# Projecting q, k and v one step ahead, and moving the cross values' copy to ScalarE, in a pipelined decoder layer

## The chip, the cores and the metric

The kernel runs on one core of a Trainium2 chip. The metric is the device time of one launch in microseconds (us). The core has five engines with a queue each: TensorE (PE, matmuls; PEld are its weight loads), VectorE (DVE), ScalarE (ACT), GpSimd (POOL) and SyncE (SP, which here only issues DMAs). Each engine takes its own instructions in program order, and semaphores order the engines among each other.

## The reference

One decoder layer with post-norm, for 16 tiles of 128 rows, 256 features, 16 heads of 16:

```python
# self attention: softmax over the 16 heads of a token, not over the sequence
q = (x @ wq.T).reshape(b, s, H, HD); k = ...; v = ...
q, k = apply_rope(q, inv_freq), apply_rope(k, inv_freq)   # (as given)
scores = einsum('bshd,bstd->bsht', q, k) / sqrt(HD)        # per token: heads x heads
attn = einsum('bsht,bstd->bshd', softmax(scores), v).reshape(b, s, D) @ wo.T
x = layernorm(x + attn)
# cross attention: softmax over the context rows, scores clipped to +-50, masked
q = x @ Wq.T + bq; k = ctx @ Wk.T + bk; v = ctx @ Wv.T + bv
probs = softmax(clip(where(mask, q k^T / 4, -10000), -50, 50))
delta = rs * ((probs @ v) @ Wo.T + bo)
x = layernorm(x + layernorm(delta) * gamma + beta)
# top-2 of 8 experts, silu(gate) * up, down projection
x = layernorm(x + moe(x))
return x
```

## The kernel before

The 16 tiles run through a software pipeline of `STEPS` = 22 steps. In step j, `tiles(j)` gives the tile of each stage: tP = j (projection of q, k, v and the regrouping of q and k), tQ = j-1 (attention scores and their exponentials), tA = j-2 (weights times values), tB = j-3 (output projection, first norm, keys and values of the cross attention, its queries), tC = j-4 (cross scores and exponentials), tD = j-5 (cross output and second norm), tF = j-6 (router, scatter of the rows to the experts). After the steps come the experts' blocks and the last norm.

Each engine has its own `step(j)`, an order written by hand. Steps 6 to 15 hold all stages.

The self attention works on another layout than the projection, so each tile makes a round trip through DRAM. PE projects (lines 428 to 437, operands xT_hi and xT_lo); ACT copies q and k out of PSUM (line 741) and DVE copies v (line 1000) into `qkv`, which the profile calls arena. SP stores it to d_qkv (line 355) and loads it back regrouped (line 361). POOL copies q and k into `qk_g` (line 892), PE transposes them (line 560), and DVE writes kTs and qTs (lines 1067, 1069), which the next step's scores use.

x^T of a tile is loaded by SP (line 358) and split by POOL into a high and a low part (lines 876, 878), which the projection multiplies separately.

Behind line 560 stand on PE, in this order: keys and values of the cross attention (lines 570, 573), a transposition of the attention output (line 583), the router's running count (lines 591, 592), the cross scores (line 602), the cross output (lines 615 to 617), the queries (line 634), and then the next step's projection, scores (lines 443, 449), and so on to line 548, the second form of the attention scores, after which ACT takes the exponentials (line 730, four of them; the norm's x1 at line 776 stands between the second and the third).

POOL also computes three reciprocal roots by power: rstd1 (line 898), rstdx (line 912) and rstd2 (line 915), adds x1b (line 901) and x2s (line 887), and scatters rows (line 906). DVE's clips of the cross exponentials are line 995, its routing lines 1010 to 1050, the mean and variance for rstd1 lines 1056 to 1064 (nm), and the copy of the cross values line 1097.

Of the kernel before, what the change touches and what calls it, by code (L numbers as in the profile page):

```python
# [10 lines left out]
ALU = mybir.AluOpType  # L11
# [37 lines left out]
def decoder_layer(nc, x, xT, ctxT, mask, wqkv, wo, wq2, wk2, wv2, wo2, bq, bk, bv, bo, gamma,  # L49
                  beta, rscale, router, wgu, wd, out):  # L50
    es = ExitStack()
    with es:
# [264 lines left out]
        def tiles(j):  # L317

            return [j - k if 0 <= j - k < B else None for k in range(7)]
# [13 lines left out]
        def _(sp):  # L333
# [13 lines left out]
            def step(j):  # L347
                tP, tQ, tA, tB, tC, tD, tF = tiles(j)
                if tP is not None:
                    if tP == 0:  # L350
                        sp.wait_ge(c_fill, 2)
                    sp.wait_ge(qk_out, tP + 1)
                    sp.wait_ge(v_out, tP + 1)
                    hold(sp, g_loaded, 16 * tP)
                    sp.dma_start(d_qkv.rearrange("h n w -> n h w"), qkv).then_inc(qkv_stored, 16)
                    if tP + 1 < B:
                        sp.wait_ge(xT_split, 2 * tP + 2)
                        sp.dma_start(xT_in[:], xT[tP + 1]).then_inc(xT_loaded, 16)
                    sp.wait_ge(qkv_stored, 16 * tP + 16)
                    hold(sp, avs_done, tP - 2)  # L360
                    sp.dma_start(qkv_g[tP % 3],
                                 d_qkv.rearrange("h (t g) w -> (h t) g w", g=NG)).then_inc(g_loaded, 16)
# [19 lines left out]
            for j in range(STEPS):  # L382
                step(j)
# [31 lines left out]
        def _(pe):  # L415
# [6 lines left out]
            def step(j):  # L422
                tP, tQ, tA, tB, tC, tD, tF = tiles(j)
                if tP is not None:
                    pe.wait_ge(xT_split, 2 * tP + 2)
                    hold(pe, v2_out, count(j, 3))
                    hold(pe, qk_out, tP)
                    for c in range(KC):
                        ins = split_matmul(X[2][:], xT_hi[:, c], xT_lo[:, c], wqkv_hi[:, c, 0:2 * D],
                                           wqkv_lo[:, c, 0:2 * D], c)  # L430
                    ins.then_inc(qk_done, 1)
                    hold(pe, qTs_out, tP)
                    hold(pe, lnx_step, 3 * count(j, 5))
                    for c in range(KC):
                        ins = split_matmul(X[3][:, 0:D], xT_hi[:, c], xT_lo[:, c], wqkv_hi[:, c, 2 * D:3 * D],
                                           wqkv_lo[:, c, 2 * D:3 * D], c)
                    ins.then_inc(v_done, 1)
# [35 lines left out]
                if tA is not None:  # L473
                    pe.wait_ge(p_exped, NB * tA + NB)
                    if tP is not None:
                        pe.wait_ge(v_out, tP + 1)
                    else:
                        pe.wait_ge(lnx_step, 3 * count(j, 5))
# [24 lines left out]
                if tD is not None:  # L503
                    pe.wait_ge(cuT_out, tD + 1)
                    if tP is not None:
                        pe.wait_ge(qk_out, tP + 1)
# [46 lines left out]
                if tP is not None:  # L553
# [3 lines left out]
                    else:  # L557
                        pe.wait_ge(v_out, tP + 1)
# [3 lines left out]
                if tB is not None:  # L562
# [3 lines left out]
                    else:  # L566
                        pe.wait_ge(qk_out, tP + 1)
# [72 lines left out]
            pe.wait_ge(wqkv_lod, 1)  # L640
            step(0)
# [67 lines left out]
        def _(act):  # L709
# [6 lines left out]
            def step(j):  # L716
                tP, tQ, tA, tB, tC, tD, tF = tiles(j)
# [20 lines left out]
                if tP is not None:  # L738
                    act.wait_ge(qk_done, tP + 1)
                    hold(act, qkv_stored, 16 * tP)  # L740
# [39 lines left out]
                if tB is not None:  # L780
# [5 lines left out]
                    ins.then_inc(kT_out, 1)  # L786
                if tC is not None:
# [26 lines left out]
            act.wait_ge(c_par, 1)  # L814
            step(0)
# [43 lines left out]
        def _(pool):  # L859
# [20 lines left out]
            def step(j):  # L880
                tP, tQ, tA, tB, tC, tD, tF = tiles(j)
                if tP is not None and tP + 1 < B:
                    split_x(tP + 1)
                if tF is not None:
                    pool.wait_ge(x2_done, tF + 1)
                    hold(pool, scattered[tF % 2], 32 * (tF // 2))
                    nc.gpsimd.tensor_tensor(x2s[tF % 2][:, 0:D + 1], x2[:, tF, 0:D + 1], second[:],  # L887
                                            ALU.add).then_inc(x2s_done, 1)
                if tP is not None:
# [4 lines left out]
                                          ).then_inc(qk_rowed, 1)  # L894
                if tB is not None:
# [52 lines left out]
            for j in range(4):  # L948
# [39 lines left out]
        def _(dve):  # L988
            def step(j):
                tP, tQ, tA, tB, tC, tD, tF = tiles(j)  # L990
# [6 lines left out]
                if tP is not None:  # L997
                    dve.wait_ge(v_done, tP + 1)
                    hold(dve, qkv_stored, 16 * tP)
# [158 lines left out]
            nc.vector.tensor_copy(unlike_r[:], unlike[:]).then_inc(c_corr, 1)  # L1158
            step(0)
# [159 lines left out]
```

## Time and profile before

| | us |
|---|---|
| median of 3 runs | 531.77 |
| lowest and highest | 531.25, 535.81 |
| the profiled execution | 540.13 |
| its span | 538.4 |
| PE busy in the span | 382.9 (71%) |
| DVE busy | 307.3 (57%) |
| ACT busy | 235.4 (44%) |
| POOL busy | 190.3 (35%) |

The span is the time from the first to the last instruction of the profiled execution. The busy time of an engine is the sum of its instructions; a part of it can lie beside work of other engines. Where an engine is idle, the profile names what ended the wait (the releaser). A granted clock of 1.00 is TensorE's upper level (2.4 GHz), 0.50 its lower (1.2 GHz), and a value between is a mean over a stretch with both.

### The profile page before, as it was taken

Reading aid. Unit: us, or ns where it says so; the run is one execution under the profiler, and the core shown is the slowest. Engines: PE = TensorE matmul, PEld = TensorE weight load, DVE = VectorE, ACT = ScalarE, POOL = GpSimd, SP = SyncE. Lnnn points to the kernel's source line nnn. Section 1 sums busy time; section 2 is a strip of 40 time slices with the busy share of each in tenths; the row PEclk is TensorE's granted clock in tenths of the full one; section 3 lists DMA queues with packets and bytes.
Section 4 is the critical chain, followed back from the end, with each engine's and each line's share of the span. In section 5 each row is a group of like instructions: output and inputs, shape, how many; then the busy total and the mean of one; then the engine's idle time right before and its main releaser. Section 6 shows DMA issues by size and latency. Waiting matters only on the chain.

```text
span 538.4 us, 11636 instructions
## 1 busy us (share of the span) xinstructions
PE 382.9 (71%) x3714; PEld 304.2 (57%) x3714; DVE 307.3 (57%) x1045; ACT 235.4 (44%) x573; POOL 190.3 (35%) x293
## 2 busy tenths in 40 slices
PE   2266787889897688978978988777661399999000
PEld 2155566768676466766766866555441278777000
DVE  4234433586783637848667577556444167766383
ACT  2012235456455345555545555676211144444144
POOL 5111101223233133242233323365532046666463
PEclk9977898998897979989989799988555599999555
DMA  8333433442443833434335232220001345452553
GB/s 215 98 89 88 119 81 78 118 100 61 111 98 84 297 89 99 101 90 109 71 98 128 51 108 40 51 60 22 20 20 60 100 109 151 145 150 87 185 173 117
DMA packets 97050, 54.81 MB, mean 102 GB/s; under 512 B 71006, under 2 KB 91871, under 8 KB 96736
## 3 DMA queue, kind: packets, MB, share of 16 engines
q1 hardware_dynamic: 93584, 45.61, 32.8%
q0 software_dynamic: 3408, 8.46, 4.3%
q8 instruction: 32, 0.52, 0.4%
q14 instruction: 26, 0.21, 0.2%
HBM read 31.82 MB, written 23.15 MB: 102 GB/s over the span
## 4 chain that ended last, share of the span: by engine, by line
issue 28%; PE 22%; DMA 19%; POOL 17%; DVE 6%; ACT 4%; SPq 3%; POOLq 0%; ACTq 0%
DMA xT_in<-xT_dram 10%; POOL d_rows L906 4%; PE SS L418 3%; PE X L705 3%; DMA d_qkv<-arena 3%; DMA arena<-d_qkv 2%; POOL rstd L915 2%; POOL x2s L887 2%; PE SS L419 2%; PE SS L420 2%; PE SS L681 2%; POOL rstdx L912 2%; POOL x1b L901 2%; POOL rstd L898 1%; POOL qk_g L892 1%
## 5 line engine op out<-in xcount | busy, mean ns | idle before, releaser
L876 POOL CAST xT_hi<-xT_in 128x256 fp32r<-128x256 f32 x16 | 6.4, 398 | 130.5 <-DMA xT_in<-xT_dram 130.5
L973 POOL DMA_INDIRECT d_y<-y_sb,dest x39 | 38.1, 978 | 27.6 <-POOL dest L968 18.4
L730 ACT ACTIVATE arena<-SS 128x512 f32<-128x512 f32 x64 | 34.2, 589 | 28.6 <-PE SS L548 28.6
L560 PE MATMUL X<-ident,qk_g 128*128 128x128 f32 x64 | 15.0, 376 | 42.3 <-POOL qk_g L892 42.3
L1006 DVE TENSOR_REDUCE m_pad<-SS 128x4 f32<-128x512 f32 x64 | 39.7, 682 | 6.0 <-PE SS L449 6.0
L723 ACT ACTIVATE ex<-SS 128x512 f32<-128x512 f32 x64 | 34.6, 598 | 17.5 <-PE SS L602 17.5
L560 PEld LDWEIGHTS X<-ident,qk_g 128*128 128x128 f32 x64 | 9.5, 185 | 48.9 <-POOL qk_g L892 48.9
L906 POOL DMA_INDIRECT d_rows<-x,pos_i x16 | 17.0, 1060 | 55.0 <-DVE pos_i L1092 54.7
L1067 DVE COPY kTs<-X 128x256 f32<-128x256 f32 x16 | 6.8, 425 | 50.3 <-PE X L560 50.3
L418 PE MATMUL X<-wqkv_hi,xT_hi 128*128 128x512 f32 (+1 forms) x64 | 25.4, 397 | 10.5 <-DVE wqkv_lo L1130 9.7
L462 PE MATMUL X<-ex,v2w 128*32 128x128 f32 x512 | 20.1, 289 | 10.9 <-DVE ex L995 10.9
L418 PE MATMUL SS<-wgu_hi,xbT_hi 128*128 x78 | 26.7, 342 | 1.6 <-issue 0.8
L995 DVE TENSOR_SCALAR ex<-ex,ex_top 128x512 f32<-128x512 f32 x64 | 26.8, 480 | 1.0 <-ACT ex L723 1.0
L681 PE MATMUL SS<-ident,xb 128*128 128x128 f32 x78 | 16.0, 289 | 15.9 <-DMA xb<-d_rows 15.9
L711 ACT ACTIVATE xbT_hi<-SS 128x256 fp32r<-128x256 f32 x39 | 15.0, 385 | 26.6 <-PE SS L681 26.4
L802 ACT ACTIVATE qT<-X,bq_par,par 128x128 f32<-128x128 f32 x64 | 24.1, 457 | 5.3 <-PE X L634 5.3
L570 PE MATMUL X<-ctxT_in,wk_sb 128*128 128x128 f32 x128 | 25.3, 364 | 0.0
L634 PE MATMUL X<-x1T,wq_sb 128*128 128x128 f32 x128 | 18.5, 288 | 8.2 <-ACT x1T L711 8.2
L419 PE MATMUL X<-wqkv_lo,xT_hi 128*128 128x512 f32 (+1 forms) x64 | 23.9, 373 | 0.0
L570 PEld LDWEIGHTS X<-ctxT_in,wk_sb 128*128 128x128 f32 x128 | 23.6, 275 | 0.3 <-issue 0.3
L420 PE MATMUL X<-wqkv_hi,xT_lo 128*128 128x512 f32 (+1 forms) x64 | 23.7, 371 | 0.0
L711 ACT ACTIVATE hidT<-X 128x128 f32<-128x128 f32 x39 | 10.8, 277 | 29.4 <-PE X L699 29.4
(225 smaller groups left out, 1156.4 us busy)
## 6 DMA issues: line engine op xcount, KB each, us to landing
d_qkv<-arena SPq DMA_DIRECT2D x16, 512.0 KB, 4.0
arena<-d_qkv SPq DMA_DIRECT2D x16, 512.0 KB, 3.2
xb<-d_rows SPq DMA_DIRECT2D x39, 130.0 KB, 2.1
arena<-d_y SPq DMA_DIRECT2D x16, 256.0 KB, 5.4
xT_in<-xT_dram SPq DMA_DIRECT2D x16, 128.0 KB, 4.1
x_in<-x_dram SPq DMA_DIRECT2D x16, 128.0 KB, 2.5
ctxT_in<-ctxT_dram SPq DMA_DIRECT2D x16, 128.0 KB, 2.1
d_attn<-attn_g SPq DMA_DIRECT2D x16, 128.0 KB, 1.7
```

Source lines behind the costliest of these rows:

```text
L418: nc.tensor.matmul(o, a_hi, w_hi, start=(c == 0), stop=False)
L419: nc.tensor.matmul(o, a_hi, w_lo, start=False, stop=False)
L420: return nc.tensor.matmul(o, a_lo, w_hi, start=False, stop=(c == KC - 1))
L570: nc.tensor.matmul(X[2][:, P * m:P * m + P], wk2_sb[:, c, P * m:P * m + P], ctxT_in[:, c], start=(c == 0), stop=(c == KC - 1))
L681: ins = nc.tensor.transpose(SS[i % 2][:, P * c:P * c + P], xb[i % NXB][:, P * c:P * c + P], ident[:])
L711: return nc.scalar.activation(o, i, ACT.Identity)
L723: nc.scalar.activation(ex[:, 512 * g:512 * g + 512], SS[g][:], ACT.Exp, scale=SCALE).then_inc(exp_done, 1)
L730: nc.scalar.activation(p_s[:, b], SS[b][:], ACT.Exp, scale=SCALE).then_inc(p_exped, 1)
L906: nc.gpsimd.indirect_dma_start(d_rows, bass.IndirectOffsetOnAxis(ap=pos_i[2 * (tF % 2) + k][:], axis=0), src, None).then_inc(scattered[tF ...
L973: nc.gpsimd.indirect_dma_start(d_y, bass.IndirectOffsetOnAxis(ap=dest[n % NDEST][:], axis=0), y_sb[n % NY][:], None, bounds_check=TRASH - ...
L995: nc.vector.tensor_scalar(e, e, EX_LO, ex_top[:, tD:tD + 1], ALU.max, ALU.min).then_inc(clipped, 1)
L1006: nc.vector.tensor_reduce(m_pad[:, b, T8:T8 + 4], SS[b][:].rearrange("p (i s) -> p i s", i=4), AX, ALU.max).then_inc(s_maxed, 1)
```

## The change

`tiles(j)` gets a new first entry, tN = j+1, the tile whose projection runs in step j. The projection on PE, the copies of q, k and v out of PSUM on ACT and DVE, and the store to d_qkv and the load back on SP belong to tN; the copy into qk_g, the transposition and kTs and qTs stay with tP. So there is a step -1, with the projection and the round trip of tile 0 alone, and step 15 has no projection.

SP issues the load of x^T first in its step, ahead of the store to d_qkv. POOL takes the copy into qk_g first, then x2s, then the split of x^T. The copy of the cross values leaves DVE (line 1097) and stands on ACT behind the keys kT. Waits are renamed with their tiles. Nothing is computed otherwise.

```diff
         def tiles(j):
-            return [j - k if 0 <= j - k < B else None for k in range(7)]
+            return [j - k if 0 <= j - k < B else None for k in range(-1, 7)]
...
 # SP
-                tP, tQ, tA, tB, tC, tD, tF = tiles(j)
-                if tP is not None:
-                    if tP == 0:
+                tN, tP, tQ, tA, tB, tC, tD, tF = tiles(j)
+                if tN is not None:
+                    if tN + 1 < B:
+                        sp.wait_ge(xT_split, 2 * tN + 2)
+                        sp.dma_start(xT_in[:], xT[tN + 1]).then_inc(xT_loaded, 16)
+                    if tN == 0:
                         sp.wait_ge(c_fill, 2)
-                    sp.wait_ge(qk_out, tP + 1)
-                    sp.wait_ge(v_out, tP + 1)
-                    hold(sp, g_loaded, 16 * tP)
+                    sp.wait_ge(qk_out, tN + 1)
+                    sp.wait_ge(v_out, tN + 1)
+                    hold(sp, g_loaded, 16 * tN)
                     sp.dma_start(d_qkv.rearrange("h n w -> n h w"), qkv).then_inc(qkv_stored, 16)
-                    if tP + 1 < B:
-                        sp.wait_ge(xT_split, 2 * tP + 2)
-                        sp.dma_start(xT_in[:], xT[tP + 1]).then_inc(xT_loaded, 16)
...
 # PE
-                if tP is not None:
-                    pe.wait_ge(xT_split, 2 * tP + 2)
+                if tN is not None:
+                    pe.wait_ge(xT_split, 2 * tN + 2)
                     hold(pe, v2_out, count(j, 3))
-                    hold(pe, qk_out, tP)
+                    hold(pe, qk_out, tN)
...
-                    hold(pe, qTs_out, tP)
+                    hold(pe, v_out, tN)
+                    hold(pe, qTs_out, j)
...
+            step(-1)
             step(0)
...
 # ACT, behind the two copies that write kT
+                    hold(act, cu_done, tB - 1)
+                    copy(v2[tB % 2][:, :, 0:HD], X[2][:, D:2 * D].rearrange("p (h d) -> p h d", d=HD)
+                         ).then_inc(v2_out, 1)
...
 # POOL
-                if tP is not None and tP + 1 < B:
-                    split_x(tP + 1)
-                if tF is not None:
-                    (x2s)
                 if tP is not None:
                     pool.wait_ge(g_loaded, 16 * tP + 16)
                     (qk_g)
+                if tF is not None:
+                    (x2s)
+                if tN is not None and tN + 1 < B:
+                    split_x(tN + 1)
...
 # DVE
-                if tB is not None:
-                    dve.wait_ge(kv2_done, tB + 1)
-                    dve.wait_ge(kT_out, tB + 1)
-                    hold(dve, cu_done, tB - 1)
-                    nc.vector.tensor_copy(v2[tB % 2][:, :, 0:HD], X[2][:, D:2 * D].rearrange("p (h d) -> p h d", d=HD)
-                                          ).then_inc(v2_out, 1)
```

POOL's queue in a full step before, from the second power of the step ahead (a row is line, operation, output and inputs, and what it waits for):

```order
L915 TENSOR_TENSOR rstd<-ve,neg_half 128x1 [waits x2_done,ve2_done]
L876 CAST xT_hi<-xT_in 128x256 [waits v_done,xT_loaded]
L878 TENSOR_TENSOR xT_lo<-xT_in,xT_hi 128x256 [waits xT_split]
L887 TENSOR_TENSOR x2s<-x,second 128x257 [waits x2_done]
L892 COPY qk_g<-arena 128x512 [waits tqk_done,g_loaded]
L898 TENSOR_TENSOR rstd<-ve,neg_half 128x1 [waits x1_done,ve1_done]
L901 TENSOR_TENSOR x1b<-x,bet_sb 128x256 [waits r2_done,x1_done]
```

The same stretch in the changed kernel, whose line numbers are a few higher:

```order
L921 TENSOR_TENSOR rstd<-ve,neg_half 128x1 [waits x2_done,ve2_done]
L891 COPY qk_g<-arena 128x512 [waits tqk_done,g_loaded]
L897 TENSOR_TENSOR x2s<-x,second 128x257 [waits x2_done]
L882 CAST xT_hi<-xT_in 128x256 [waits v_done,xT_loaded]
L884 TENSOR_TENSOR xT_lo<-xT_in,xT_hi 128x256 [waits xT_split]
L904 TENSOR_TENSOR rstd<-ve,neg_half 128x1 [waits x1_done,ve1_done]
L907 TENSOR_TENSOR x1b<-x,bet_sb 128x256 [waits r2_done,x1_done]
```

The copy of q and k has moved ahead of x2s and of the split; the split still stands ahead of rstd1 (the power that waits for ve1_done).

SP's queue in a full step before, between two loads of the attention output (arena is qkv in the store and qkv_g in the load):

```order
L374 DMA attn<-d_attn 128x16x16 [waits attnT_done,attn_stored]
L355 DMA d_qkv<-arena 128x16x64 [waits g_loaded,v_out,qk_out]
L358 DMA xT_in<-xT_dram 128x256 [waits xT_split]
L361 DMA arena<-d_qkv 128x1024 [waits avs_done,qkv_stored]
L365 DMA x_in<-x_dram 128x256 [waits r1_done]
L367 DMA ctxT_in<-ctxT_dram 128x256 [waits kv2_done]
L371 DMA d_attn<-attn_g 128x256 [waits attn_loaded,attn_g_out]
```

And now:

```order
L374 DMA attn<-d_attn 128x16x16 [waits attnT_done,attn_stored]
L352 DMA xT_in<-xT_dram 128x256 [waits xT_split]
L358 DMA d_qkv<-arena 128x16x64 [waits g_loaded,v_out,qk_out]
L361 DMA arena<-d_qkv 128x1024 [waits avs_done,qkv_stored]
L365 DMA x_in<-x_dram 128x256 [waits r1_done]
L367 DMA ctxT_in<-ctxT_dram 128x256 [waits kv2_done]
L371 DMA d_attn<-attn_g 128x256 [waits attn_loaded,attn_g_out]
```

The load of x^T no longer stands behind the store, which waits for the copies out of PSUM.

ACT's queue in the changed kernel, from the last two attention exponentials to the cross exponentials (line 713 is the helper that copies):

```order
L732 ACTIVATE arena<-SS 128x512 [waits st_done] x2
L786 ACTIVATE kT<-X,bk_sb 128x128 [waits x_done,kv2_done]
L786 ACTIVATE kT<-X,bk_sb 128x128
L713 ACTIVATE v2w<-X 128x16x16 [waits cu_done]
L725 ACTIVATE ex<-SS 128x512 [waits cu_done,x_done]
L725 ACTIVATE ex<-SS 128x512 [waits x_done]
L713 ACTIVATE x1T<-X 128x256 [waits q2_done,x1T_done]
```

The row of v2w is the new one; the others stand in the same order before.

## Rows read from the trace of the kernel before

**Rows 1.** Chain of waits, step 12: start us, length us, engine and piece.

```profile
246.27 4.22 DMA xT_in<-xT_dram
```

**Rows 2.** Waits, all engines and SP: waiter <- releaser: us, times, longest us.

```profile
POOL xT_hi L876 <- DMA xT_in<-xT_dram: 130.5, 16, 14.2
PE X L560 <- POOL qk_g L892: 42.3, 16, 8.7
...
SPq L328 <- DVE arena L1000: 73.5, 14, 10.2
```

**Rows 3.** Windows: from:to, length, busy us of PE, PEld, DVE, ACT, POOL; PEclk.

```profile
212.53:215.43 2.90, 2.90 (x22) 2.73 (x22) 1.22 (x4) 2.31 (x6) 1.18 (x2) 1.00 0.01 4
253.81:258.36 4.55, 4.55 (x22) 4.07 (x22) 1.22 (x4) 2.31 (x6) 1.28 (x2) 0.62 0.11 34
...
215.43:229.97 14.54, 13.79 (x184) 10.71 (x183) 11.97 (x43) 7.85 (x19) 4.05 (x6) 1.00 0.43 96
```

**Rows 4.** Timeline of PE, steps 10 to 13: start us, length us, what, [wait].

```profile
212.53 0.66 PE L560 MATMUL X<-ident,qk_g 128*128 128x128 f32 x4 [1.78 <-POOL qk_g L892]
...
250.98 1.03 PE L548 MATMUL SS<-qTs,kTs 32*128 32x256 f32 x16
...
258.36 1.15 PE L602 MATMUL SS<-qT,kT 32*128 32x256 f32 x16
...
271.88 1.03 PE L548 MATMUL SS<-qTs,kTs 32*128 32x256 f32 x16
```

**Rows 5.** Timeline of PE, steps 5, 15 and 16.

```profile
100.18 1.03 PE L548 MATMUL SS<-qTs,kTs 32*128 32x256 f32 x16
...
320.92 1.15 PE L602 MATMUL SS<-qT,kT 32*128 32x256 f32 x16
...
333.85 1.03 PE L548 MATMUL SS<-qTs,kTs 32*128 32x256 f32 x16
```

**Rows 6.** Timeline of PE, steps 1 and 4 of the fill, line 560 with its wait.

```profile
37.00 1.12 PE L560 MATMUL X<-ident,qk_g 128*128 128x128 f32 x4 [0.76 <-POOL qk_g L892]
...
83.81 1.12 PE L560 MATMUL X<-ident,qk_g 128*128 128x128 f32 x4 [2.15 <-POOL qk_g L892]
```

**Rows 7.** Timeline of all engines, end of step 8 and step 9.

```profile
172.07 0.97 SPq L379 DMA_DIRECT2D wd_sb<-wd_dram  x1
...
182.71 1.03 PE L548 MATMUL SS<-qTs,kTs 32*128 32x256 f32 x16
...
184.19 0.14 DVE L1064 TENSOR_SCALAR nm<-mv 128x1 f32<-128x1 f32 x1
...
187.12 0.40 POOL L876 CAST xT_hi<-xT_in 128x256 fp32r<-128x256 f32 x1 [10.76 <-DMA xT_in<-xT_dram]
...
188.28 0.72 POOL L887 TENSOR_TENSOR x2s<-x,second 128x257 f32<-128x257 f32 x1
189.98 0.61 POOL L892 COPY qk_g<-arena 128x512 f32<-128x512 f32 x1 [0.98 <-DMA arena<-d_qkv]
190.55 0.55 POOL L898 TENSOR_TENSOR rstd<-ve,neg_half 128x1 f32<-128x1 f32 x1
...
191.97 1.06 ACT L730 ACTIVATE arena<-SS 128x512 f32<-128x512 f32 x2
...
196.18 1.17 PE L602 MATMUL SS<-qT,kT 32*128 32x256 f32 x16
```

**Rows 8.** Timeline of POOL and DVE, steps 7 and 8.

```profile
139.08 0.72 POOL L878 TENSOR_TENSOR xT_lo<-xT_in,xT_hi 128x256 fp32r<-128x256 f32 x1
139.20 0.63 DVE L1046 TENSOR_TENSOR picked<-hot 128x8 fp32r<-128x8 f32 x1
...
159.85 0.17 DVE L1046 TENSOR_TENSOR picked<-hot 128x8 fp32r<-128x8 f32 x1
```

**Rows 9.** Groups by line: what xcount, then busy us, mean ns, idle before.

```profile
L1097 DVE COPY v2w<-X 128x256 f32<-128x256 f32 x16 | 6.7, 418 | 0.3 <-issue 0.3
...
L711 ACT ACTIVATE ctxnT<-X 128x256 f32<-128x256 f32 x16 | 6.1, 384 | 28.1 <-PE X L539 28.1
```

More of the change, by code:

```diff
@@ L380, in step @@
                     sp.dma_start(wgu_in[:], wgu).then_inc(l_gu, 16)
-            for j in range(STEPS):
+            for j in range(-1, STEPS):
                 step(j)
@@ L474, in step @@
                     pe.wait_ge(p_exped, NB * tA + NB)
-                    if tP is not None:
-                        pe.wait_ge(v_out, tP + 1)
+                    if tN is not None:
+                        pe.wait_ge(v_out, tN + 1)
                     else:
@@ L504, in step @@
                     pe.wait_ge(cuT_out, tD + 1)
-                    if tP is not None:
-                        pe.wait_ge(qk_out, tP + 1)
+                    if tN is not None:
+                        pe.wait_ge(qk_out, tN + 1)
                     else:
@@ L557, in step @@
                     else:
-                        pe.wait_ge(v_out, tP + 1)
+                        pe.wait_ge(v_out, tN + 1)
                     for m in range(4):
@@ L737, in step @@
                                          ).then_inc(x2_done, 1)
-                if tP is not None:
-                    act.wait_ge(qk_done, tP + 1)
-                    hold(act, qkv_stored, 16 * tP)
+                if tN is not None:
+                    act.wait_ge(qk_done, tN + 1)
+                    hold(act, qkv_stored, 16 * tN)
                     copy(qkv[:, :, 0:2 * HD].rearrange("p h (m d) -> p m h d", m=2),
@@ L814, in _ @@
             act.wait_ge(c_par, 1)
+            step(-1)
             step(0)
@@ L880, in step @@
             def step(j):
-                tP, tQ, tA, tB, tC, tD, tF = tiles(j)
-                if tP is not None and tP + 1 < B:
-                    split_x(tP + 1)
-                if tF is not None:
[L885 to L888, printed above, removed]
+                tN, tP, tQ, tA, tB, tC, tD, tF = tiles(j)
                 if tP is not None:
@@ L894, in step @@
                                           ).then_inc(qk_rowed, 1)
+                if tF is not None:
+                    pool.wait_ge(x2_done, tF + 1)
+                    hold(pool, scattered[tF % 2], 32 * (tF // 2))
+                    nc.gpsimd.tensor_tensor(x2s[tF % 2][:, 0:D + 1], x2[:, tF, 0:D + 1], second[:],
+                                            ALU.add).then_inc(x2s_done, 1)
+                if tN is not None and tN + 1 < B:
+                    split_x(tN + 1)
                 if tB is not None:
@@ L947, in _ @@
             pool.wait_ge(c_const, 6)
-            for j in range(4):
+            for j in range(-1, 4):
                 if j == 3:
@@ L996, in step @@
                                                 ).then_inc(clipped, 1)
-                if tP is not None:
-                    dve.wait_ge(v_done, tP + 1)
-                    hold(dve, qkv_stored, 16 * tP)
+                if tN is not None:
+                    dve.wait_ge(v_done, tN + 1)
+                    hold(dve, qkv_stored, 16 * tN)
                     nc.vector.tensor_copy(qkv[:, :, 2 * HD:3 * HD], X[3][:, 0:D].rearrange("p (h d) -> p h d", d=HD)
@@ L1158, in _ @@
             nc.vector.tensor_copy(unlike_r[:], unlike[:]).then_inc(c_corr, 1)
+            step(-1)
             step(0)
```

14 lines of the change are left out of this document (7 added, 7 removed).

## The prediction, made before the changed kernel ran

> **What bounds the kernel now.** I read the waits first. GpSimd (POOL) waits 130.5 us for the load of x^T, far the longest sum, and TensorE (PE) waits 42.3 us at line 560 for POOL's copy of q and k [rows 2]. Both are one story, which the chain of waits shows: it runs through the x^T load of nearly every full step [rows 1]. SyncE (SP) issues that load only behind the d_qkv store, so behind the projection of the same step; POOL takes it ahead of everything else, and PE stands before line 560 until POOL has come to the copy.
>
> Next I read one step on PE. Call E the end of the attention scores (line 548: its start plus its length) and C the start of the cross scores (line 602). Between C and the next E lie 14.55 us in step 12 [rows 4] and 14.54 in step 10, of which PE is busy 13.79 at a granted clock of 1.00 [rows 3]: that stretch is full and does not give way. Between E and C it does: in step 12 E is 252.01, C 258.36, so 6.35 us. They are a wait for POOL of 1.8 (line 560 starts at 253.81) and then 4.55 us of work at a mean granted clock of 0.62; the same 22 matmuls took 2.90 us in step 10 at 1.00 [rows 3]. So the gap before line 560 costs twice, once as a wait and in some steps again in the clock behind it.
>
> **The change part by part.** *The q/k copy a step early.* For tile t the store and load of d_qkv now run in step t-1, so at line 560 the copy lies more than a step's half back; I cost that wait at nothing, covered by the 14.55 us stretch. What is late next is C itself, which also waits for the four attention exponentials on ScalarE. The second pair of these stands behind x1, and x1 behind POOL's rstd1. VectorE's nm for it ends 0.59 us after E where POOL does not disturb it (184.33 against E at 183.74, step 9). From rstd1's start at 190.55 to the end of the exponentials at 193.03 are 2.48 us [rows 7]. So with POOL free, C can be E + 0.59 + 0.09 for the hand-over + 2.48 + 0.05, about E + 3.2. PE alone would be there at E + 0.05 + 2.90 with a full clock and E + 4.6 at the level of step 12. Lower bound 3.2, upper 4.6 for every full step.
>
> *The full steps 5 to 15.* From E of step 5 (101.21) to E of step 16 (334.88) are 233.67 us [rows 5]. Ten stretches of 14.55 and the last, which has no projection, of 13.96 (320.92 to 334.88) make 159.46. The other 74.2 are E to C in eleven steps, 6.75 each. Ten at 3.2 are 32.0.
>
> *Step 9 keeps a stall.* SP issues the expert weights (first wd_sb) at the end of step 8, 11.67 us before E of step 9, and x^T still queues behind them: POOL's split began 15.05 us after that issue, 3.4 after E [rows 7]. The split stays ahead of rstd1 in POOL's order. So there C is landing + 1.2 (split: 0.40 and 0.72 and a hand-over) + 2.5, that is 3.2 if the load were on time and E + 7.1 if it lands as now. I take 6.1, near the row, since the d_qkv store no longer stands ahead of it. Before it was 12.44. The eleven steps then need 38.1 for 74.2: **36.1 us less**.
>
> *The fill.* In steps 1 to 4 the waits at line 560 are 0.76, ..., 2.15, four of them, 7.0 together [rows 6]; between them stand the same score chains as now. They go: **7.0**. Step 0 keeps its 8.7 us wait (the longest in [rows 2]): the first projection and the first round trip now form step -1, at the same place in time. So the extra step adds nothing to the path. The projection that leaves step 14's end shortens its stretch by 14.55 - 13.96 = **0.6**.
>
> *The cross values on ScalarE.* A 128x256 copy takes 418 ns on VectorE and 384 on ScalarE [rows 9]. ScalarE does it behind kT, before the cross exponentials. ScalarE is through with the score exponentials at about C, and the cross exponentials need line 602's first results, so kT and the values fall into the time of line 602; at 0.38 us a copy, three copies take 1.1. If line 602 is quicker, the rest, at most 0.3 us per step, comes onto ScalarE, with x1T queued behind. VectorE loses 0.42 us behind which it now waits for line 617 anyway. I cost it at 0; bounds 0 and 3 us in all.
>
> *POOL's order against VectorE.* The copy of q and k, x2s and the split now run at the head of the step, beside VectorE's clips (line 995), not beside its routing. What that can cost is shown by picked: 0.17 us alone, 0.63 while POOL's xT_lo ran [rows 8]. The routing gets this back, and that is in the 0.59 above. The clips may pay it. Bounds per step: 0, and 2.45 if VectorE waited out all four operations (0.40, 0.72, 0.72, 0.61 [rows 7, 8]). I take 0.3, half of the q/k copy, since only that one falls on the clips and the reduces behind them read PSUM: **-3.0**.
>
> *The clock.* Without the gap PE is nearly always busy, yet in some steps a wait at C remains. I count four of ten steps at C = E + 4.55: 4 x 1.35 = **-5.4**.
>
> Sum: 36.1 + 7.0 + 0.6 - 3.0 - 5.4 = 35.3 us off the profiled execution's 540.13, so 505. The median of the three runs is 531.77, 8.4 below; the same sum gives **496.5**, and I predict 496. If those 8.4 us lie in the very waits that go, the gain of an ordinary run is smaller by up to that much: 505.
>
> **Rivals.** *Low clock in every step.* C at E + 4.55 throughout: 10 x 1.35 = 13.5 instead of 5.4, 27.2 us gained, 504.6. For it: 0.62 in step 12 [rows 3]. Against it: step 10, with a wait of 1.78 us before line 560, kept 1.00 [rows 3, 4].
>
> *POOL and VectorE block each other.* If each of POOL's four operations holds up VectorE for its whole length, every full step loses 2.45 instead of 0.3: 21.5 us more, a gain of 14, 518. For it: picked [rows 8]. Against it: the clips and the reduces take most of that time, and no row shows a reduce that waits. The Trainium skill, page "SBUF — State Buffer", section "Who interferes with whom", states such a rule: a GpSimd operation and a VectorE operation that uses both ports take a shared port pair as an exclusive lock, the later one blocks until the first ends, while a tensor_reduce on trn2 never contends. By it picked's 0.63 is a block, which the trace agrees with, and the four reduces would be safe.
>
> *The x^T load comes late in every step (slower).* POOL still takes the split before rstd1. C is the load's landing + 3.7. With 7.6 us from fill and end, the kernel turns slower once x^T lands later than E + 3.7 in every step, since (3.7 + 3.7 - 6.75) x 11 = 7. If SP came to the load only at E, it would land 4.22 later [rows 1], C at E + 7.9: 11 x 1.2 - 7.6 = 5.6 us lost, 537.4. Against it: the load now stands at the head of SP's step, where SP today idles 73.5 us in 14 waits, 5.2 each, before the store [rows 2]; issued where SP now issues the expert weights, 11.67 us before E, it would land 7.4 before E.
>
> **How the numbers follow.** The forecast (488, with nothing paid to ports or clock, to 501) gets 0.62, the low clock 0.18, the ports 0.13, the late load 0.07, of which 0.03 end within 1%. The range 486 to 511 holds the first two, with the 8.4 us between profile and median on the upper side and 2 below for what ScalarE's faster copy may give. One per cent, 5.3 us, is about what a measurement of this kernel can tell from no change. So faster 0.93, same 0.03, slower 0.04.
>
> **What would show it.** In the profile after: no wait for POOL's q/k copy at line 560 except in step 0; POOL's wait for x^T small except in step 9; E to C near 3.2 us, ended by ScalarE's exponentials, with 14.5 to 14.9 behind it; a granted clock near 1.00 from step 5 to 15. Wrong would be: clips or small VectorE operations that grow (ports), C waiting for kT or values, or POOL idle before the split in every step.

## The result, and the profile after

The changed kernel takes **494.06 us** (median of 4 runs, 492.71 to 498.59), the kernel before 533.79 beside it (4 runs, 531.25 to 541.59). The ratio is 0.927, with a 95% interval from 0.920 to 0.934. The profiled execution takes 493.75 us with a span of 492.0, against 540.13 and 538.4 before: 46.4 us less, while the medians differ by 39.7. Ratios and intervals are of fast runs alone (a run more than 1.5% above the fastest of its kernel counts as slow), while medians and ranges are of all runs, so a ratio need not be the quotient of the medians. In the changed kernel profile and median agree; the 8.4 us by which the profile of before stood above the median shown in front have gone.

Below, line numbers are those of the changed kernel, which differ from those of before by a few: E is the end of line 549, C the start of line 603, the transposition is line 561, the copy into qk_g line 891.

From the page of the changed kernel, the busy times and the granted clock in 40 slices, and then from the waits (waiter <- releaser: us, times, longest):

```profile
PE 365.5 (74%) x3714; PEld 288.8 (59%) x3714; DVE 301.2 (61%) x1029; ACT 238.1 (48%) x589; POOL 192.4 (39%) x293
...
PEclk9878799999999999999999999775555899999555
...
POOL rstd L904 <- DVE nm L1070: 79.7, 15, 7.1
POOL xT_hi L882 <- DMA xT_in<-xT_dram: 33.7, 6, 8.0
...
PE SS L603 <- ACT arena L732: 7.6, 13, 1.6
```

POOL's wait for x^T has gone from 130.5 in 16 to 33.7 in 6 [rows 2]. POOL now waits for VectorE's nm: it has come from behind to ahead of the norm. PE's 42.3 us before the transposition [rows 2] are no longer in its list of waits but for step 0:

```profile
22.21 0.66 PE L561 MATMUL X<-ident,qk_g 128*128 128x128 f32 x4 [2.07 <-POOL qk_g L891]
```

What stands in their place is small: at C, PE waits 7.6 us for ScalarE's exponentials. Step 7, timeline (start us, length us, engine, line, what; in brackets idle time and what ended it):

```profile
126.71 0.81 PE L549 MATMUL SS<-qTs,kTs 32*128 32x256 f32 x12
127.46 0.66 PE L561 MATMUL X<-ident,qk_g 128*128 128x128 f32 x4
127.97 0.14 DVE L1070 TENSOR_SCALAR nm<-mv 128x1 f32<-128x1 f32 x1
128.19 0.55 POOL L904 TENSOR_TENSOR rstd<-ve,neg_half 128x1 f32<-128x1 f32 x1 [5.75 <-DVE nm L1070]
129.61 1.06 ACT L732 ACTIVATE arena<-SS 128x512 f32<-128x512 f32 x2
130.92 1.15 PE L603 MATMUL SS<-qT,kT 32*128 32x256 f32 x16 [0.49 <-ACT arena L732]
131.06 0.40 ACT L713 ACTIVATE v2w<-X 128x256 f32<-128x256 f32 x1
132.06 1.08 ACT L725 ACTIVATE ex<-SS 128x512 f32<-128x512 f32 x2 [0.59 <-PE SS L603]
```

E is 126.71 + 0.81 = 127.52, C is 130.92: E to C takes 3.40 us, where step 12 of before took 6.35 [rows 4]. PE goes from the scores to the transposition without a wait. Windows (from:to, length, then busy us of PE, PEld, DVE, ACT, POOL, granted clock, DMA share, GB/s), from E to E: a step of the fill, a full step, step 9, and the last step:

```profile
61.36:75.70 14.34, 11.71 (x140) 9.33 (x139) 6.65 (x16) 6.87 (x17) 2.42 (x4) 1.00 0.44 101
...
127.52:145.46 17.94, 16.70 (x208) 13.49 (x207) 13.79 (x49) 11.40 (x27) 7.23 (x10) 1.00 0.40 92
...
163.40:182.42 19.02, 16.70 (x208) 13.49 (x207) 14.05 (x49) 11.40 (x27) 8.31 (x12) 1.00 0.57 148
...
271.34:288.12 16.78, 15.08 (x194) 11.50 (x194) 13.00 (x48) 10.93 (x26) 5.35 (x7) 1.00 0.20 48
```

A full step is 17.94 us long, the same to 0.01 in every step from 6 to 13 but step 9, and PE is busy for 16.70 of it at a granted clock of 1.00. Before, one such step could be 18.65 and another 22.82. The account from E to E, before and after:

| stretch | before | after | less |
|---|---|---|---|
| start to E of step 1 | 36.24 | 35.40 | 0.84 |
| E of step 1 to E of step 5 | 64.97 | 56.40 | 8.57 |
| E of step 5 to E of step 16 | 233.67 | 196.32 | 37.35 |
| E of step 16 to the end of the span | 203.5 | 203.9 | -0.4 |

Most of the third row lies between E and C. In its eleven steps PE waited 26.5 us there before, and the 22 matmuls behind each wait took 47.5 us together, where at a clock of 1.00 they take 2.90 each, 31.9 in all. So some 15.6 us were lost to the lower clock, in eight of the eleven steps. Both are gone, and 6.5 us of waits at C have come.

### The profile page after: what moved, and what is told of

Read it like the earlier page. It is cut to its first block, busy times and chain, and to the rows that moved or that the text cites. A ratio compares the mean times of both kernels' runs of the same rounds, so it can differ in the third digit from the quotient of the medians.

```text
span 492.0 us, 11624 instructions
## 1 busy us (share of the span) xinstructions
PE 365.5 (74%) x3714; PEld 288.8 (59%) x3714; DVE 301.2 (61%) x1029; ACT 238.1 (48%) x589; POOL 192.4 (39%) x293
## 4 chain that ended last, share of the span: by engine, by line
issue 31%; PE 30%; POOL 18%; DMA 7%; ACT 5%; DVE 5%; SPq 2%; POOLq 0%; ACTq 0%
POOL d_rows L912 4%; PE SS L418 4%; DMA xT_in<-xT_dram 4%; PE X L707 3%; PE SS L419 2%; PE SS L420 2%; PE SS L683 2%; POOL x2s L897 2%; PE SS L549 2%; POOL qk_g L891 2%; POOL rstdx L918 1%; DVE m_pad L1012 1%; POOL x1b L907 1%; POOL rstd L904 1%; POOL xT_lo L884 1%
## 5 line engine op out<-in xcount | busy, mean ns | idle before, releaser
L979 POOL DMA_INDIRECT d_y<-y_sb,dest x39 | 38.1, 978 | 27.7 <-POOL dest L974 18.2
L1012 DVE TENSOR_REDUCE m_pad<-SS 128x4 f32<-128x512 f32 x64 | 39.7, 682 | 5.1 <-PE SS L450 4.7
L904 POOL TENSOR_TENSOR rstd<-ve,neg_half 128x1 f32<-128x1 f32 x16 | 8.8, 551 | 79.7 <-DVE nm L1070 79.7
L1001 DVE TENSOR_SCALAR ex<-ex,ex_top 128x512 f32<-128x512 f32 x64 | 30.4, 535 | 1.6 <-ACT ex L725 1.6
L683 PE MATMUL SS<-ident,xb 128*128 128x128 f32 x78 | 16.0, 289 | 15.6 <-DMA xb<-d_rows 15.6
L603 PE MATMUL SS<-qT,kT 32*128 32x256 f32 x256 | 19.3, 416 | 7.6 <-ACT arena L732 7.6
L1102 DVE BATCH_NORM_STATS2 stx<-X 128x6 f32<-128x256 f32 x16 | 6.9, 432 | 28.3 <-PE X L618 28.3
L1235 DVE SCALAR_TENSOR_TENSOR gt<-th,SS 128x128 f32<-128x128 f32 x39 | 11.2, 288 | 20.7 <-ACT th L850 20.7
L1229 DVE TENSOR_TENSOR xbT_lo<-SS,xbT_hi 128x256 fp32r<-128x256 f32 x39 | 16.2, 415 | 12.3 <-ACT xbT_hi L713 12.3
L707 PE MATMUL X<-wd_sb,hidT 128*128 x78 | 23.5, 384 | 0.0
L463 PEld LDWEIGHTS X<-ex,v2w 128*32 128x32 f32 x512 | 13.4, 114 | 16.7 <-issue 12.2
```

Of the source, the lines that this page charges most:

```text
L463: ins = nc.tensor.matmul(X[0][CW * i:CW * i + CW, P * g:P * g + P], v2w[tD % 2][:, at:at + CW], ex[:, (GH * g + i) * P:(GH * g + i) * P + ...
L683: ins = nc.tensor.transpose(SS[i % 2][:, P * c:P * c + P], xb[i % NXB][:, P * c:P * c + P], ident[:])
L707: nc.tensor.matmul(X[2 + n % 2][:, 0:D], hidT[n % 2][:], wd_sb[:, bass.ds(off[n], D)], start=True, stop=True).then_inc(b_y, 1)
L979: nc.gpsimd.indirect_dma_start(d_y, bass.IndirectOffsetOnAxis(ap=dest[n % NDEST][:], axis=0), y_sb[n % NY][:], None, bounds_check=TRASH - ...
L1001: nc.vector.tensor_scalar(e, e, EX_LO, ex_top[:, tD:tD + 1], ALU.max, ALU.min).then_inc(clipped, 1)
L1012: nc.vector.tensor_reduce(m_pad[:, b, T8:T8 + 4], SS[b][:].rearrange("p (i s) -> p i s", i=4), AX, ALU.max).then_inc(s_maxed, 1)
```

## The experiments

Each ran beside the kernel before; its median was 537.43 us beside the first four (24 runs), 534.83 beside the next four (7 runs), 532.99 beside the last three (11 runs). E1, E5 and E16 are E of these steps in the profiled execution. E1 moves by itself: over the seven kernels that begin as the changed kernel does or nearly so it lies between 33.54 and 36.80. So kernels near each other are best compared from E1 on, and step by step.

### The round trip put back into the step

POOL again waits, ahead of the copy into qk_g, for the round trip that began in the same step. The load of x^T stays at the head of SP's step.

```diff
 # POOL, the head of its step; x2s (tF) and the split move up with it
+                if tN is not None and tN + 1 < B:
+                    split_x(tN + 1)
...
+                if tN is not None:
+                    pool.wait_ge(g_loaded, 16 * tN + 16)
                 if tP is not None:
                     pool.wait_ge(g_loaded, 16 * tP + 16)
...
-                if tN is not None and tN + 1 < B:
-                    split_x(tN + 1)
```

> The changed kernel, in which POOL takes split, x2s and then the copy of q and k, and the copy waits for the round trip of the tile that this step projects: the old dependence put back, with the projection, the early x^T load and the values on ScalarE left as they are. Round-trip theory (the store and load of d_qkv inside the step made the gap before the transposition): the gap of 1.5 to 2.5 us is back, E to C near 6 us in the full steps, a granted clock under 1.00 behind the gap, 520 to 532 us. Load theory (POOL's wait for x^T made it): x^T is still early, so under 505 us.

Measured: **534.62 us** (532.53 to 541.0), ratio 0.997, interval 0.991 to 1.002. Waits, and step 12:

```profile
POOL qk_g L900 <- DMA arena<-d_qkv: 90.1, 15, 7.1
...
PE X L561 <- POOL qk_g L900: 36.9, 15, 8.7
...
252.66 0.61 POOL L900 COPY qk_g<-arena 128x512 f32<-128x512 f32 x1 [6.89 <-DMA arena<-d_qkv]
253.32 1.12 PE L561 MATMUL X<-ident,qk_g 128*128 128x128 f32 x4 [2.09 <-POOL qk_g L900]
...
257.53 1.15 PE L603 MATMUL SS<-qT,kT 32*128 32x256 f32 x16
```

With the wait for the round trip the gain is gone; E to C lies between 3.86 and 6.81 us in steps 5 to 14 but step 9, where about 6 was expected, and the time is above the expected 520 to 532. But not all of the loss is that of the full steps: against the changed kernel E1 comes 9.6 us later and E1 to E5 takes 6.2 more, as the first steps now stand through a round trip each with little beside it. From E5 to E16 it is 220.83 us, 24.5 more than 196.32 but 12.8 less than 233.67 before. POOL's old order, which this kernel has too, makes up 3.6 of the 24.5 (199.92 in the run of that name below), and the wait the other 20.9. The full steps of kernels that have the wait differ among themselves (227.79 and 233.84 in the two that follow), so about 7 to 13 us of the 37.35 are not shown to hang on this wait.

### The load of x^T alone at the head

The kernel before, with only SP's load of x^T moved ahead of the d_qkv store.

```diff
 # SP
                 if tP is not None:
+                    if tP + 1 < B:
+                        sp.wait_ge(xT_split, 2 * tP + 2)
+                        sp.dma_start(xT_in[:], xT[tP + 1]).then_inc(xT_loaded, 16)
...
                     sp.dma_start(d_qkv.rearrange("h n w -> n h w"), qkv).then_inc(qkv_stored, 16)
-                    if tP + 1 < B:
-                        sp.wait_ge(xT_split, 2 * tP + 2)
-                        sp.dma_start(xT_in[:], xT[tP + 1]).then_inc(xT_loaded, 16)
```

> The kernel before with one edit: SP issues the x^T load at the head of its step. Load theory: POOL's 130 us of waiting for x^T vanish and with them the gap on PE, 495 to 510 us. Round-trip theory: POOL then waits for d_qkv's load instead, the gap before line 560 stays at 1.5 to 2 us in the full steps, 522 to 534 us.

Measured: **536.95 us** (529.47 to 541.67), ratio 0.993, interval 0.987 to 0.999. Its waits:

```profile
POOL qk_g L892 <- DMA arena<-d_qkv: 97.5, 16, 7.9
...
POOL xT_hi L876 <- DMA xT_in<-xT_dram: 42.9, 6, 10.2
...
PE X L560 <- POOL qk_g L892: 41.2, 16, 8.5
```

The wait for x^T falls from 130.5 to 42.9 us, and 97.5 us of waiting for the load back of d_qkv stand up behind it; PE waits 41.2 at line 560 instead of 42.3. The waits of the kernel before hold the second wait too, 16 times, behind those for x^T:

```profile
POOL qk_g L892 <- DMA arena<-d_qkv: 23.4, 16, 6.9
```

The longest sum in the waits was the first of two that ended near each other, and the second ended later. The load back is issued behind a store that must have landed, and that pair held the step by itself; x^T lay beside it.

### The cross values alone, both ways

The changed kernel with the copy of the cross values left on VectorE, and the kernel before with only that copy on ScalarE. The diff is that of the second; the first is its reverse.

```diff
 # ACT, behind kT
+                    hold(act, cu_done, tB - 1)
+                    copy(v2[tB % 2][:, :, 0:HD], X[2][:, D:2 * D].rearrange("p (h d) -> p h d", d=HD)
+                         ).then_inc(v2_out, 1)
 # DVE
-                    nc.vector.tensor_copy(v2[tB % 2][:, :, 0:HD], X[2][:, D:2 * D].rearrange("p (h d) -> p h d", d=HD)
-                                          ).then_inc(v2_out, 1)
```

> The changed kernel with the copy of the cross values left on VectorE, where it was. Both main theories: VectorE waits for line 618 there anyway, so the step stays 17.9 to 18.0 us and the time 492 to 497 us. Rival (the values' move carries part of the gain, by freeing VectorE or the PSUM bank): 0.3 us or more per full step, 498 us or more.

> The kernel before with only the cross values moved to ScalarE behind kT. Both main theories: no change, 528 to 538 us, E to C as before. Rival (the values' move carries part of the gain): 520 us or less.

Measured: values on VectorE **495.44 us** (492.26 to 498.31), ratio 0.923 (0.916 to 0.930); the kernel before with values on ScalarE **532.35** (529.09 to 536.58), ratio 1.006 (0.997 to 1.015). The first cross exponential with the values on VectorE:

```profile
130.26 0.41 DVE L1100 COPY v2w<-X 128x256 f32<-128x256 f32 x1
130.61 1.08 ACT L725 ACTIVATE ex<-SS 128x512 f32<-128x512 f32 x2 [0.87 <-PE SS L603]
```

ScalarE stands idle 0.87 us there for the cross scores, and 0.59 in the changed kernel, where it has copied the values first. On ScalarE the copy lies in that gap, and with the copy on VectorE the cross exponentials come no earlier, 1.13 us behind C against 1.14 in step 7. From E5 to E16 the two kernels take 196.41 and 196.32 us. This half of the change carries nothing.

### The load of x^T behind the load back

```diff
 # SP
                 if tN is not None:
-                    if tN + 1 < B:
-                        sp.wait_ge(xT_split, 2 * tN + 2)
-                        sp.dma_start(xT_in[:], xT[tN + 1]).then_inc(xT_loaded, 16)
...
                                  d_qkv.rearrange("h (t g) w -> (h t) g w", g=NG)).then_inc(g_loaded, 16)
+                    if tN + 1 < B:
+                        sp.wait_ge(xT_split, 2 * tN + 2)
+                        sp.dma_start(xT_in[:], xT[tN + 1]).then_inc(xT_loaded, 16)
```

> The changed kernel, with SP's load of x^T behind the d_qkv store and load back, where the kernel before has it. Theory (in the changed kernel x^T is early only because its load stands at the head of SP's step): the load back was issued 1.65 us before E (end of the attention scores), so x^T is issued at about E - 1.3, lands 3.5 to 4.2 later at E + 2.2 to 2.9, the split takes 1.2, and C (start of the cross scores) follows 2.73 behind rstd1: E to C 6.1 to 6.8 instead of 3.40 in each full step, 27 to 34 us more than the changed kernel, 520 to 530 us; PE waits at C, not at the transposition. Rival (the load's place does not matter, since the load alone in the kernel before changed nothing): 492 to 498 us.

One clause of this is wrong: the kernel before issues x^T between the store and the load back (lines 355, 358, 361), not behind both. Measured: **538.64 us** (533.95 to 539.0), ratio 1.010, interval 1.005 to 1.016. Step 7, and two of PE's waits:

```profile
149.34 0.42 SPq L362 DMA_DIRECT2D xT_in<-xT_dram  x1
150.84 1.03 PE L549 MATMUL SS<-qTs,kTs 32*128 32x256 f32 x16
152.57 0.40 POOL L882 CAST xT_hi<-xT_in 128x256 fp32r<-128x256 f32 x1 [7.16 <-DMA xT_in<-xT_dram]
153.74 0.55 POOL L904 TENSOR_TENSOR rstd<-ve,neg_half 128x1 f32<-128x1 f32 x1
156.47 1.15 PE L603 MATMUL SS<-qT,kT 32*128 32x256 f32 x16 [1.69 <-ACT arena L732]
...
PE SS L603 <- ACT arena L732: 22.0, 13, 2.9
PE X L418 <- POOL xT_lo L884: 19.0, 4, 9.5
```

The mechanism is as expected: x^T is late, the split stands ahead of rstd1, and C follows it by 2.73 us (153.74 to 156.47). The sizes are not: x^T landed 0.7 behind E, not 2.2 to 2.9, since it was issued 2.5 us ahead of E. So E5 to E16 rose by 18.9 us, not 27 to 34. Of these, 12.1 lie between E and C, and 6.8 between C and the next E, in four stretches at a lower clock; the longest of them, behind a wait of 2.88 us at C, was 17.33 instead of 14.54:

```profile
176.79:194.12 17.33, 16.58 (x184) 12.76 (x185) 10.73 (x35) 8.10 (x21) 4.63 (x6) 0.81 0.85 271
```

This was not foreseen, and neither was the start: E1 comes 12.5 later and E1 to E5 takes 7.7 more, where PE stands before the projection itself, up to 9.5 us for one split. So the place of the load is worth as much here as the round trip's: with either of them put back behind the step's own work, the gain is gone. The load at its old place between store and load back was not tried.

### POOL's old order

The changed kernel, with the split first, then x2s, then the copy into qk_g.

```diff
 # POOL; x2s (tF) moves up too, between the two
+                if tN is not None and tN + 1 < B:
+                    split_x(tN + 1)
...
                 if tP is not None:
                     pool.wait_ge(g_loaded, 16 * tP + 16)
...
-                if tN is not None and tN + 1 < B:
-                    split_x(tN + 1)
```

> The changed kernel with POOL's order as in the kernel before: the split of x^T, then x2s, then the copy into qk_g. Theory (the copy needs to be early only where something holds POOL, and x^T lands early in the full steps): steps of 17.94 us as in the changed kernel, except step 9, where the split waits for x^T behind the expert weights and now holds back the copy and x2s too; E to C there rises from 4.48 to 5.7 (two operations of 0.6 more before rstd1), and the fill loses 1 to 3 us: 494 to 498 us. Rival (the new order on POOL is what took the wait away): the copy behind the split comes late in every step, 1 us or more in each of eleven: above 505 us.

Measured: **500.73 us** (499.62 to 501.26), ratio 0.936 (0.930 to 0.943), above the 494 to 498 expected. Every full step but step 9 has E to C at 3.40 and is 17.94 to 17.96 long. Step 9, with a window behind PE's wait:

```profile
167.85 0.40 POOL L882 CAST xT_hi<-xT_in 128x256 fp32r<-128x256 f32 x1 [9.54 <-DMA xT_in<-xT_dram]
...
170.34 0.87 PE L561 MATMUL X<-ident,qk_g 128*128 128x128 f32 x4 [3.84 <-POOL qk_g L898]
...
170.34:174.89 4.55, 4.55 (x22) 4.19 (x23) 1.22 (x4) 2.31 (x6) 1.18 (x2) 0.62 0.43 144
```

E to C is 8.39 us there, not 5.7: behind the wait of 3.84 the 22 matmuls run at a mean granted clock of 0.62 and take 4.55, to the hundredth what they took in step 12 of before [rows 3]. E1 is at 38.37, 3.0 later, and from E1 on 3.7 us are lost, all of them in step 9. So the new order on POOL is a guard for the step in which x^T is late, not what makes the full steps short.

### x2s ahead of the copy

```diff
 # POOL
+                if tF is not None:
+                    pool.wait_ge(x2_done, tF + 1)
...
                 if tP is not None:
                     pool.wait_ge(g_loaded, 16 * tP + 16)
...
-                if tF is not None:
-                    pool.wait_ge(x2_done, tF + 1)
```

> The changed kernel, with POOL's x2s ahead of the copy into qk_g, so that other POOL work stands beside VectorE's clips. Theory (POOL and VectorE hold each other up, but off the path): the lengths of the clips and of qk_g change by tenths of a us, E to C stays 3.4 and C to E 14.54, the time stays within 1 us of the changed kernel. Rival (the clips' growth from 1.66 to 2.02 us costs time): with shorter clips the time falls by up to 0.36 us a step, 4 us in all; with longer ones it rises as much.

Measured: **494.81 us** (492.18 to 497.41), beside 494.85 (494.12 to 495.5) of the changed kernel run once more:

> The changed kernel once more, as the measure for the three others beside it: 492 to 498 us, a step of 17.94 us, E to C (end of the attention scores to start of the cross scores) 3.40, C to the next E 14.54.

First the clips, the copy and the reduces in step 6 of the changed kernel, then those of this one:

```profile
118.61 2.02 DVE L1001 TENSOR_SCALAR ex<-ex,ex_top 128x512 f32<-128x512 f32 x4
119.45 0.90 POOL L891 COPY qk_g<-arena 128x512 f32<-128x512 f32 x1
...
L1012 DVE TENSOR_REDUCE m_pad<-SS 128x4 f32<-128x512 f32 x64 | 39.7, 682 | 5.1 <-PE SS L450 4.7
L1001 DVE TENSOR_SCALAR ex<-ex,ex_top 128x512 f32<-128x512 f32 x64 | 30.4, 535 | 1.6 <-ACT ex L725 1.6
```

```profile
118.49 1.66 DVE L1001 TENSOR_SCALAR ex<-ex,ex_top 128x512 f32<-128x512 f32 x4
121.12 0.61 POOL L896 COPY qk_g<-arena 128x512 f32<-128x512 f32 x1
...
L1012 DVE TENSOR_REDUCE m_pad<-SS 128x4 f32<-128x512 f32 x64 | 39.7, 683 | 8.1 <-PE SS L450 8.1
L1001 DVE TENSOR_SCALAR ex<-ex,ex_top 128x512 f32<-128x512 f32 x64 | 26.8, 480 | 1.6 <-ACT ex L725 1.6
```

In the changed kernel the copy falls on the clips: the four take 2.02 us instead of 1.66, the copy 0.90 instead of 0.61. Here it falls on the reduces, and all are at their own length. The step is 17.95 in both, to 0.01, and C to E 14.54 to 14.55: 0.36 us more on VectorE cost nothing there. The stretch from E of step 14 to E of step 15 holds no projection any more. There PE comes to the weights times values sooner, and it does wait for the longer clips:

```profile
263.05 2.02 DVE L1001 TENSOR_SCALAR ex<-ex,ex_top 128x512 f32<-128x512 f32 x4
265.12 0.42 PE L463 MATMUL X<-ex,v2w 128*32 128x128 f32 x8 [0.32 <-DVE ex L1001]
```

With x2s ahead that wait is gone and the stretch from E14 to E15 takes 16.80 us instead of 17.14. From E5 to E16 it is 195.44 instead of 196.32; the rest is in step 9, where x^T landed 0.10 behind E, not 0.59.

### The split behind x1b

```diff
 # POOL
-                if tN is not None and tN + 1 < B:
-                    split_x(tN + 1)
                 if tB is not None:
                     pool.wait_ge(ve1_done, tB + 1)
...
+                if tN is not None and tN + 1 < B:
+                    split_x(tN + 1)
```

> The changed kernel, with POOL's split of x^T behind x1b instead of ahead of rstd1. Theory (in step 9 the split waits for x^T behind the expert weights and holds rstd1): E to C of step 9 falls from 4.48 to 3.40 us, the other steps stay, about 1 us less in all: 493 to 494 us. Rival (step 9 is late for another reason, or the late split holds up the projection): step 9 stays at 4.48, or a wait for the split appears on PE at the projection.

Measured: **495.47 us** (492.64 to 497.73), ratio 0.930 (0.925 to 0.936). In step 9 E to C is 3.40, from 4.48; the other full steps stay; E1 to E16 takes 251.70 us instead of 252.72. The 1.0 us is there in the trace and too small for the medians.

### All four exponentials ahead of the norm

```diff
 # ACT
                 if tQ is not None:
-                    exp_s(0)
-                    exp_s(1)
+                    for b in range(NB):
+                        exp_s(b)
                 if tB is not None:
                     act.wait_ge(pow1, tB + 1)
...
-                if tQ is not None:
-                    exp_s(2)
-                    exp_s(3)
```

> The changed kernel, with all four score exponentials ahead of the norm's x1 on ScalarE. Theory (what is left between E and C is ScalarE's chain: two exponentials, the wait for rstd1, x1, two exponentials): the four exponentials of 0.53 us follow each other, C comes no later than PE's own work behind E, 2.90 to 3.0 us at a granted clock of 1.00, so 0.4 us less in each of eleven steps: about 489 us. Rival (the norm is the next chain): x1 comes 1 us later, so x1b, the scatter and PE's transposition of x1 come later, a new wait stands on PE between C and the next E, that stretch grows past 14.54, and the time stays at 493 or rises.

Measured: **489.69 us** (487.25 to 493.56), ratio 0.919 (0.912 to 0.926), beside 494.85 of the changed kernel. Step 7:

```profile
124.71 2.06 ACT L732 ACTIVATE arena<-SS 128x512 f32<-128x512 f32 x4 [0.91 <-PE SS L549]
...
127.52 1.15 PE L603 MATMUL SS<-qT,kT 32*128 32x256 f32 x16
...
132.20 0.48 DVE L1113 SCALAR_TENSOR_TENSOR r<-gx,rstdx,x1b 128x256 f32<-128x256 f32 x1 [0.91 <-POOL rstdx L915]
```

The exponentials are done 0.75 us before C, and C has no wait. E (124.69) to C takes 2.83 us, which is PE's own work; C to E stays at 14.54, the step is 17.37. From E5 to E16 it is 190.38 us instead of 196.32: 7.2 less from E to C, of which step 9 and the last two stretches give back 1.3. This kernel is faster than both of the case.

### Both together

The two diffs above in one kernel.

> The changed kernel with all four score exponentials ahead of x1 on ScalarE, and the split of x^T behind x1b on POOL. Theory (with the exponentials first C hangs on PE alone, so the norm's delay in step 9 is already off the path): as with the exponentials first alone, 489 to 490 us, steps of 17.37; step 9's 17.57 becomes 17.37. Rival (POOL's late split falls on VectorE's routing): steps longer than 17.4, above 491 us.

Measured: **491.78 us** (489.61 to 492.61), ratio 0.921 (0.917 to 0.925). The rival's time came, but not by its way: VectorE's routing keeps its lengths. With x1 later, x1b is later too, and the split of 1.2 us now stands between it and the scatter and rstdx. VectorE waits longer for rstdx:

```profile
136.10 0.48 DVE L1113 SCALAR_TENSOR_TENSOR r<-gx,rstdx,x1b 128x256 f32<-128x256 f32 x1 [1.41 <-POOL rstdx L915]
```

1.41 us instead of 0.91, C to E is 14.76 instead of 14.54, and the full steps are 17.6 long. From E5 to E16 it is 192.15 us, 1.8 more than with the exponentials first alone; the ranges of the two kernels' runs overlap. By the trace, the split is better left ahead of rstd1 there.

## Why the prediction was right, and where it was wrong

**The bound.** The place was right: the wait before the transposition, with POOL behind it, and the stretch from C to E that does not give way (14.54 in the changed kernel, as [rows 3]). The story of it was half wrong. The prediction read the chain and the longest wait as the x^T load; the load alone at the head took nothing away. The round trip of d_qkv bound as well, and ended later. This did no harm, as the change moves both.

**C = E + 3.2.** Measured 3.40 in nine of eleven steps. Three pieces came out to the hundredth or nearly so: nm ends 0.59 behind E (128.11), rstd1 starts 0.08 later, and from there to the end of the exponentials (129.61 + 1.06 = 130.67) are 2.48. The hand-over from ScalarE to PE was mis-sized: 0.25 us (130.67 to 130.92), not 0.05. That is 0.2 in each full step, some 2 us.

**Step 9.** Forecast E + 6.1, measured 4.48:

```profile
151.16 1.30 SPq L379 DMA_DIRECT2D wd_sb<-wd_dram  x1
...
163.99 0.40 POOL L882 CAST xT_hi<-xT_in 128x256 fp32r<-128x256 f32 x1 [6.99 <-DMA xT_in<-xT_dram]
165.15 0.55 POOL L904 TENSOR_TENSOR rstd<-ve,neg_half 128x1 f32<-128x1 f32 x1
...
167.88 0.93 PE L603 MATMUL SS<-qT,kT 32*128 32x256 f32 x12 [1.57 <-ACT arena L732]
```

The mechanism was right, and the late split shows it. The landing was mis-sized: 12.8 us behind the issue of wd, where before had 15.05 [rows 7], so 0.6 behind E and not 2.4. The prediction stayed near the row of before, though it knew that the store ahead of the load was gone. The two misses nearly cancel: E to C in the eleven steps sums to 38.3 us, forecast 38.1.

**Fill and end.** Forecast 7.0, measured 8.57 from E1 to E5. The waits are gone, and so, from step 3 on, is the slow clock behind them, which was counted for the full steps alone: the window of step 3 to 4 went from 18.48 us at 0.91 to 14.34 at 1.00, for a wait of 2.44. The end gave 1.5 us instead of 0.6, since two stretches became shorter, not one: 13.74 and 13.38. That step 0 keeps its 8.7 us was wrong in size: PE stands 2.07 us there, because the projection of tile 1 now fills the rest; the transposition starts at 22.21, and before at 22.59. So it counts for little, and the extra step costs nothing, as forecast.

**The cross values at 0.** Right, shown from both sides.

**The ports, -3.0.** The contention is there, and the loss is 0.3 us, in step 14 alone. The clips grew by 0.36 us in a step and the copy by 0.29; the change of order that takes this away gives no time back in the steps with a projection. The clips were charged to the path without looking at what waits for them. The Trainium skill, page "SBUF — State Buffer", section "Who interferes with whom", states an exclusive lock on the shared port pair for a VectorE operation that uses both ports, and that a tensor_reduce on trn2 never contends. The trace fits it: both grow where they meet (the longest clip takes 834 ns, the median one 481), and the reduces stay at 682 ns with POOL's split beside them. That one waits for the whole of the other is not shown by these lengths.

**The clock, -5.4.** Waits at C remained, of 0.5 us and one of 1.57, but not one step paid for them; the granted clock is 1.00 in every window from E of step 3 to E of step 16. The step that failed took the low clock of step 12 as something that goes on in four of ten steps without the gap. In the full steps the rows show it behind a PE wait, but the wait's length does not settle it: in the kernel with the round trip put back, these windows lie behind waits of 2.09 and 2.33 us:

```profile
253.32:257.53 4.21, 4.21 (x22) 4.04 (x22) 1.22 (x4) 2.31 (x6) 1.18 (x2) 0.67 0.00 0
233.76:236.66 2.90, 2.90 (x22) 2.73 (x22) 1.22 (x4) 2.31 (x6) 1.19 (x2) 1.00 0.00 0
```

The longer wait kept the clock. With the load of x^T behind the load back it is the same for waits at C, the case that the prediction had in mind: the stretch behind is at 0.81 after a wait of 2.88 us and at 0.89 after 2.32 and twice after 1.80, but at 1.00 after 2.73. So the cost is there behind some of these waits, and the changed kernel had none of their length. What else decides it was not tried.

**From the profile to the median.** The sum gave 505 for the profiled execution; it is 493.75. The 11.1 us between are the 8.4 of the two deductions, of which next to nothing came, 1.6 of fill, 0.9 of the end, 0.8 of start, less 0.2 from E to C and 0.4 at the tail. The forecast then took the 8.4 us of profile over median along, which landed it at 496. This was the second miss, and it hid the first: that the forecast came within 2 us of the median is luck in part, as two errors of 8.4 us cancelled. The prediction named the case in which those 8.4 lie in the waits that go, and that case came. The median of the changed kernel stands 0.3 from its profiled execution. The kernel before with the cross values on ScalarE, a change that carries nothing, bears it out: its profiled execution took 532.33 us, 7.8 less than that of the kernel before, and 7.0 of these lie between E1 and E16 (291.69 us against 298.64).

**The rivals.** Low clock in every step and ports that hold up every step both fell. The late load fell for this change, as x^T lands in time in all full steps but step 9. But as a mechanism it is real: with the load behind the load back the kernel took 538.64, where the prediction priced that rival at 537.4, by landings later than those that came and without the fill.

## What to carry to other kernels

When two transfers feed the same engine and end near each other, the waits and the chain can put nearly all of the time down to the one that the engine takes first, as here; move one alone, and the other can take its place. A deduction for a busier engine or a port belongs in a sum only after the question who waits for the work that grows. When a wait goes, look at the chain that now ends last and reorder it: here ScalarE's exponentials behind the norm were worth another 5 us.

## What was not expected of the hardware

The time that a wait on PE costs again in clock, and that the wait's length does not tell it: 22 matmuls that take 2.90 us at a clock of 1.00 took 4.55 behind a wait of 1.09 us (step 6 of the kernel before), 5.53 behind one of 2.20 (its step 14, at 0.50 throughout), 4.21 behind one of 2.09, and 2.90 behind one of 2.33.
